# One item sequence for the quantizing stage, and the head weight products moved into it

## What was changed

The quantizing stage becomes one sequence of 50 items of at most 512 columns (22 weight chunks, 16 token tiles, and the four down chunks in three pieces each); all copies out of PSUM are ScalarE's. The products of the 16 heads are made in the same sequence, one head about every three items, with two buffers for loaded weights and for results. Their rounded parts and rests go to DRAM, `B` too, and latent attention loads `B` during its first batch. What is left of the preparation stage does the tokens and the context alone, with its statistics batch by batch. The semaphores of a stage are cleared by SyncE in the stage that follows it, in ranges, in place of a block between the two; the 5 squares that opened the quantizing stage now stand between its items.

```diff
+        PIECES = ((0, 4), (4, 8), (8, FC))
+        DOWN = N + NT
+        ALL = DOWN + KC * len(PIECES)
         LAG = 2
-        TOPS = ((0, 6), (6, 14), (14, N))
-        TOPS_AT = {4: 1, 11: 2}
...
-        def keep_chunk(kind, c, copy):
-            if kind is DOWN:
-                for b, (x, y) in enumerate(((0, 8), (8, FC))):
-                    ins = copy(w_dT[:, x:y, c * P:(c + 1) * P], ps_t[:, 2 * (c % 2) + b, :(y - x) * P].rearrange("p (c n) -> p c n", n=P))
-            else:
-                out = qT[:, c, :, :] if kind is TOKENS else w_guT[:, :, c * P:(c + 1) * P]
-                ins = copy(out, ps_t[:, c % 4, :D].rearrange("p (c n) -> p c n", n=P))
-            ins.then_inc(kept[keeper(kind, c)], 1)
+        TOPS = ((0, 2), (2, 7), (7, 14), (14, N))
+        SCALES_AT = N + 9
...
+        def piece(o):
+            c, i = divmod(o - DOWN, len(PIECES))
+            return (c, *PIECES[i])
+        def source(o):
+            if is_weight(o):
+                return raw[:, o, :], inv, o
+            if is_token(o):
+                return raw[:, o - N, :], tok_inv, o - N
+            c, x, y = piece(o)
+            return raw_d[:, c, x * P:y * P], inv, N + c
+        def target(o):
+            if is_weight(o):
+                return w_guT[:, :, o * P:(o + 1) * P]
+            if is_token(o):
+                return qT[:, o - N, :, :]
+            c, x, y = piece(o)
+            return w_dT[:, x:y, c * P:(c + 1) * P]
+        def blocks(o):
+            return KC if o < DOWN else piece(o)[2] - piece(o)[1]
+        def part(a, o):
+            return a[:, o % SLOTS, :blocks(o) * P]
...
+        def reuse(eng, sem, o):
+            after(eng, sem, o - SLOTS + 1)
+        def head_at(o):
+            k = (o - 1) * H // (ALL - 7)
+            return k if 0 <= k < H and (o < 2 or (o - 2) * H // (ALL - 7) < k) else None
...
+            def store_scales():
+                sp.wait_ge(scaleT_done, 1)
+                sp.dma_start(scale_dram, scaleT[:]).then_inc(scale_stored, 16)
+            def load_scales():
+                sp.wait_ge(scale_stored, 16)
+                sp.dma_start(scale_rows[:], scale_dram.rearrange("(o c) p -> o (c p)", o=1).broadcast_to([P, (N + KC) * P])).then_inc(rows_loaded, 16)
+            def load_mid(k):
+                sp.dma_start(mid_weights[:, k % 2, :], d["head_weights"][k // 2][:, (k % 2) * HEAD_WIDTH:(k % 2) * HEAD_WIDTH + MID_WIDTH]).then_inc(mid_loaded[k % 2], 16)
+            def load_out(k):
+                sp.dma_start(out_weights[:, k % 2, :], d["head_weights"][k // 2][:, (k % 2) * HEAD_WIDTH + MID_WIDTH:(k % 2 + 1) * HEAD_WIDTH]).then_inc(out_loaded[k % 2], 16)
...
+            clear_stale(sp)
+            for k in range(H):
+                if k + 2 < H:
+                    sp.wait_ge(b_mm, k + 1)
+                    load_out(k + 2)
+                    sp.wait_ge(a_mm, k + 1)
+                    load_mid(k + 2)
+                sp.wait_ge(b_lo, k + 1)
+                sp.dma_start(scr["b"][k], b_parts[:, k % 2].rearrange("p a n -> p (a n)").bitcast(F32)).then_inc(b_stored[k % 2], 16)
+                if k % 2:
+                    sp.wait_ge(a_lo, k // 2 + 1)
+                    sp.dma_start(scr["a"][k // 2], a_parts[:].rearrange("p a c h r -> p (a c h r)").bitcast(F32)).then_inc(a_stored, 16)
+                if k == H - 4:
+                    store_scales()
+                if k == H - 3:
+                    load_scales()
             sp.wait_ge(rows_loaded, 16)
+            for s in range(2):
+                sp.wait_ge(b_stored[s], 16 * HP)
...
+            def keep_mid(k):
+                act.wait_ge(mid_mm, k + 1)
+                after(act, a_mm, k - 1)
+                act.activation(mid[:, k % 2, :], ps_m[:, :R], ACT.Copy).then_inc(mid_done, 1)
+            def keep_out(k):
+                act.wait_ge(b_mm, k + 1)
+                after(act, b_stored[k % 2], 16 * (k // 2))
+                act.activation(b_parts[:, k % 2, 0, :], ps_b[:, k % 2, :], ACT.Copy).then_inc(b_hi, 1)
+            def keep_queries(i):
+                act.wait_ge(a_mm, 2 * i + 2)
+                after(act, a_stored, 16 * i)
+                act.activation(a_parts[:, 0], ps_a[:], ACT.Copy).then_inc(a_hi, 1)
+            def heads(o):
+                if (k := head_at(o - 2)) is not None:
+                    keep_mid(k)
+                if (k := head_at(o - 3)) is not None:
+                    keep_out(k)
+                if (k := head_at(o - 5)) is not None and k % 2:
+                    keep_queries(k // 2)
...
+            scale_item(0)
+            for o in range(ALL + LAG):
+                if o + 1 < ALL:
+                    scale_item(o + 1)
+                heads(o)
+                if 5 <= o < 5 + SQUARE_LAG:
+                    square(NT - SQUARE_LAG + o - 5)
+                if o >= LAG:
+                    keep_item(o - LAG)
         @block.tensor
...
+            def head_mid(k):
+                pe.wait_ge(mid_loaded[k % 2], 16 * (k // 2 + 1))
+                after(pe, mid_done, k)
+                w = mid_weights[:, k % 2, :]
+                for c in range(QC):
+                    ins = pe.matmul(ps_m[:, :R], w[:, c * P:(c + 1) * P], w[:, QC * P + c * R:QC * P + (c + 1) * R], start=(c == 0), stop=(c == QC - 1))
+                ins.then_inc(mid_mm, 1)
+            def head_out(k):
+                pe.wait_ge(out_loaded[k % 2], 16 * (k // 2 + 1))
+                after(pe, b_lo, k - 1)
+                pe.matmul(ps_b[:, k % 2, :], out_weights[:, k % 2, :DC], out_weights[:, k % 2, DC:], start=True, stop=True).then_inc(b_mm, 1)
+            def head_queries(k):
+                pe.wait_ge(mid_done, k + 1)
+                if k % 2 == 0:
+                    after(pe, a_lo, k // 2)
+                for c in range(KC):
+                    ins = pe.matmul(ps_a[:, c, k % 2, :], mid_weights[:, k % 2, QC * (P + R) + c * P:QC * (P + R) + (c + 1) * P], mid[:, k % 2, :], start=True, stop=True)
+                ins.then_inc(a_mm, 1)
...
+            def heads(o):
+                if (k := head_at(o)) is not None:
+                    head_mid(k)
+                if (k := head_at(o - 1)) is not None:
+                    head_out(k)
+                if (k := head_at(o - 3)) is not None:
+                    head_queries(k)
...
+            for o in range(ALL):
+                heads(o)
+                pe.wait_ge(rounded, o + 1)
+                reuse(pe, kept, o)
+                if o == SCALES_AT:
+                    pe.wait_ge(scales, 3 * len(TOPS) + 1)
+                    pe.transpose(ps_st, scale[:], identf[:])
+                for k in range(blocks(o)):
+                    ins = pe.transpose(ps_t[:, o % SLOTS, k * P:(k + 1) * P], q[:, o % SLOTS, k * P:(k + 1) * P], ident_b[:])
+                ins.then_inc(turned, 1)
...
+            def keep_out_rest(k):
+                dve.wait_ge(b_hi, k + 1)
+                dve.tensor_tensor(b_parts[:, k % 2, 1, :], ps_b[:, k % 2, :], b_parts[:, k % 2, 0, :].bitcast(F32), ALU.subtract).then_inc(b_lo, 1)
+            def keep_queries_rest(i):
+                dve.wait_ge(a_hi, i + 1)
+                dve.tensor_tensor(a_parts[:, 1], ps_a[:], a_parts[:, 0].bitcast(F32), ALU.subtract).then_inc(a_lo, 1)
+            def heads(o):
+                if (k := head_at(o - 4)) is not None:
+                    keep_out_rest(k)
+                if (k := head_at(o - 6)) is not None and k % 2:
+                    keep_queries_rest(k // 2)
+            def shift_item(o):
+                dve.wait_ge(scaled, o + 1)
+                dve.wait_ge(sized, o + 1)
+                dve.scalar_tensor_tensor(part(v, o), part(big, o), SUBNORMAL_ROUNDER, part(v, o), ALU.max, ALU.add).then_inc(shifted, 1)
...
+            def round_item(o):
+                dve.wait_ge(shifted, o + 1)
+                reuse(dve, turned, o)
+                dve.scalar_tensor_tensor(part(q, o), part(big, o), SUBNORMAL_ROUNDER, part(v, o), ALU.max, ALU.subtract).then_inc(rounded, 1)
...
+            weight_tops(1)
+            for o in range(ALL + 3):
+                if o == 4:
+                    weight_tops(2)
+                if o == 11:
+                    weight_tops(3)
+                if o == NT:
+                    token_tops(0)
+                if o == N - 3:
                     token_tops(1)
-                    dve.wait_ge(tok_maxima, 2)
-                    dve.tensor_scalar(tok_scale[:], tok_top[:], 1.0 / FP8_MAX, None, ALU.mult).then_inc(tok_scales, 1)
...
-            dve.wait_ge(rstd_done, 1)
-            dve.tensor_tensor(out_scale[:], tok_scale[:], rstd[:], ALU.mult).then_inc(tok_scales, 1)
+                    make_token_scales()
+                if o == N + 2:
+                    variances()
+                if o == N + 5:
+                    down_tops()
+                if o == N + 12:
+                    output_scales()
+                if o < ALL:
+                    shift_item(o)
+                if 0 < o <= ALL:
```

(201 more changed lines are left out.)

286 lines of the change are left out of this document (58 added, 228 removed).

## What the kernel has to compute

```python
x = x + _L0_xattn_ref(ctx_512, ctx_512, masks, _layernorm(x), ...)     # masked attention
x = x + _L0_ffn_ref(_layernorm(x), w_gate, w_up, w_down, idx_up, idx_down)
x = x + _L1_xattn_ref(_layernorm(x), ctx_512, Wq, w_kc_q, w_kc_kv, W_qr, W_kr, Wo)
x = x + _L1_ffn_ref(_layernorm(x), ...)                                # routed experts

# _L0_ffn_ref: weights and tokens are quantized, row by row
w_scale = max(abs(W), axis=1) / 448.0
qw = fp8(W / w_scale)

# _L1_xattn_ref, for each of 16 heads
q_big = (hidden_q @ Wq.T)[h] @ w_kc_q[h]        # 128 -> 384
q_r = q_big @ W_qr[h]                           # 384 -> 64
k_r = kv_rope @ W_kr[h]
ctx_c = softmax(q_r @ k_r.T) @ kv_rope
out = (ctx_c @ w_kc_kv[h].T) ... @ Wo.T
```

## Baseline

| | |
|---|---|
| median of 3 runs | 1366.34 us (1365.0 to 1368.33) |
| the profiled execution | 1366.9 us, span 1365.1 us |
| TensorE busy | 1118.6 us, 82% of the span |
| VectorE busy | 970.1 us, 71% |
| ScalarE busy | 692.2 us, 51% |
| GpSimd busy | 425.0 us, 31% |
| mean granted clock of TensorE | 0.899 of full speed |

### Its profile

The page is one execution under the profiler, slowest core; times in us unless marked ns, Lnnn a source line. Parts: engine busy times, 40 slices in busy tenths (PEclk is TensorE's granted clock), DMA queues, the critical chain, the costliest instruction groups (busy, mean ns, idle before and its releaser), DMA issues. The chain is left out here.

```text
span 1365.1 us, 18968 instructions
## 1 busy us (share of the span) xinstructions
PE 1118.6 (82%) x5589; PEld 840.9 (62%) x5605; DVE 970.1 (71%) x1908; ACT 692.2 (51%) x1359; POOL 425.0 (31%) x395
## 2 busy tenths in 40 slices
PE   5421358887677478999999999999999999948998
PEld 2111134443465356888888888888888888737886
DVE  6899759999653257777777777777777777538885
ACT  4874736666142156565655556565556555312211
POOL 3550023544610034333433333333433333200000
PEclk8855569998777589999999999999999999978999
DMA  8400140000399662326343252433433331051001
GB/s 289 138 1 0 51 151 1 31 32 31 123 346 320 212 165 78 94 57 178 79 132 96 70 157 85 118 94 100 138 104 107 104 82 31 2 208 41 32 31 47
DMA packets 70908, 141.80 MB, mean 104 GB/s; under 512 B 8237, under 2 KB 36679, under 8 KB 69575
## 3 DMA queue, kind: packets, MB, share of 16 engines
q1 hardware_dynamic: 67943, 131.20, 31.4%
q0 software_dynamic: 2912, 9.96, 2.3%
HBM read 77.16 MB, written 30.42 MB: 79 GB/s over the span
## 5 line engine op out<-in xcount | busy, mean ns | idle before, releaser
L1282 POOL TENSOR_TENSOR l_prob<-l_prob,l_rinv 128x512 f32<-128x512 f32 x256 | 266.7, 1042 | 502.4 <-DVE l_rinv L1445 502.4
L1404 ACT ACTIVATE l_pT<-l_psp 128x512 fp32r<-128x512 f32 x256 | 153.4, 599 | 238.6 <-PE l_psp L1324 238.6
L1337 PE MATMUL l_psc<-l_pT,l_kv 128*128 128x512 f32 x768 | 240.9, 422 | 0.0
L1453 DVE TENSOR_REDUCE l_nmax<-l_pss 128x1 f32<-128x512 f32 x256 | 174.9, 683 | 63.0 <-PE l_pss L1317 60.4
L1457 DVE TENSOR_TENSOR l_pT<-l_psp,l_pT 128x512 fp32r<-128x512 f32 x256 | 176.6, 690 | 57.7 <-ACT l_pT L1404 57.0
L1352 PE MATMUL l_pso<-out_w,l_cT 128*128 (+1 forms) x768 | 208.8, 395 | 3.1 <-DVE l_acc L1470 3.1
L1409 ACT ACTIVATE l_prob<-l_pss,l_nmax 128x512 f32<-128x512 f32 x256 | 175.5, 686 | 46.7 <-DVE l_nmax L1453 41.4
L1352 PEld LDWEIGHTS l_pso<-out_w,l_cT 128*128 128x128 f32 x768 | 143.8, 188 | 38.9 <-DVE l_acc L1470 4.9
L1324 PE MATMUL l_psp<-ident,l_prob 128*128 128x128 f32 x1024 | 156.1, 275 | 10.4 <-POOL l_prob L1282 10.2
L1317 PE MATMUL l_pss<-l_kst,l_qst 128*128 128x512 f32 x512 | 161.1, 396 | 2.7 <-DMA l_kst<-l_kpair 1.5
L1324 PEld LDWEIGHTS l_psp<-ident,l_prob 128*128 128x128 f32 x1024 | 124.2, 140 | 55.8 <-POOL l_prob L1282 27.8
(11 more groups left out here) (201 smaller groups left out, 1772.0 us busy)
## 6 DMA issues: line engine op xcount, KB each, us to landing
l_kst<-l_kpair SPq DMA_DIRECT2D x128, 256.0 KB, 4.4
l_aw<-s_a SPq DMA_DIRECT2D x32, 512.0 KB, 3.2
p_w<-in_head_weights SPq DMA_DIRECT2D x8, 1728.0 KB, 10.8
s_xT<-p_xT SPq DMA_DIRECT2D x16, 512.0 KB, 8.3
l_xT<-s_xT SPq DMA_DIRECT2D x16, 512.0 KB, 7.2
x_res<-in_x SPq DMA_DIRECT2D x4, 1024.0 KB, 11.9
s_x<-x_res SPq DMA_DIRECT2D x4, 1024.0 KB, 4.4
s_a<-p_a SPq DMA_DIRECT2D x8, 512.0 KB, 8.0
```

The source lines that it names most:

```text
L1282: pool.tensor_tensor(prob[:, j % 4, :], prob[:, j % 4, :], rinv[:, j % 4:j % 4 + 1].broadcast_to([P, S]), ALU.mult).then_inc(normed, 1)
L1337: ins = pe.matmul(ps_c[:, slot, :], kv[:, x, c, :], pT[:, slot, y, c, :], start=(c == 0 and m == 0), stop=(c == TPB - 1 and m == 2))
L1404: act.activation(pT[:, (at // 4) % 2, 0, :, (at % 4) * P:(at % 4 + 1) * P], ps_p[:, at % 2, :].rearrange("p (c n) -> p c n", n=P), ACT.Cop ...
L1453: dve.tensor_reduce(nmax[:, j % 4:j % 4 + 1], ps_s[:, j % 2, :], AX_X, ALU.max, negate=True).then_inc(max_done, 1)
```

## Timing with the edit

Change in run time: -2.6%.

The changed kernel takes 1330.71 us (median, 1328.41 to 1333.93) against 1366.98 us for the kernel before (1365.0 to 1368.33). The ratio is 0.9737, with a 95% interval of 0.9711 to 0.9764: faster by 36 us. The profiled execution has a span of 1327.5 us against 1365.1 us, 37.6 us less, at a mean granted clock of 0.916 against 0.899.

The account below looks back on a forecast made before the run. Transfers with each step's TensorE chain bound the preparation stage, and full VectorE and ScalarE would bound the quantizing stage. 1366 - 50 + 24 - 5 + 1 = 1336 us, 8 times in 10 between 1314 and 1354.

Parts of the forecast that it names:

- The preparation would lose 50 us: Preparation stage: bound by transfers with each step's chain through TensorE, it falls from about 110 us to 60, gaining 50 us.
- What is left would be VectorE's, about 42 us and some waits: Preparation stage without heads: VectorE's normalizing, rests, statistics and context take about 42 us, plus some waits on transposes.
- about 40 us, 14 MB at 357 GB/s: Preparation stage without heads: some 14 MB of stores remain, taking about 40 us at 357 GB/s.
- The quantizing stage would grow by 24 us, since ScalarE and VectorE would both be full: Quantizing stage: two full engines waiting in strict order, with TensorE at half clock, make it about 24 us longer.
- ScalarE's work had been put at 41 us more: Quantizing stage: copies, squares and smaller pieces add about 41 us to ScalarE, bringing it to 115 to 120 us.
- TensorE at half clock was the strongest way to a slower kernel: Quantizing stage: slow head products delay transposes, growing it 60 us or more, kernel about 1372 us; slower given chance 0.03.
- Clearing in the next stage would give 5 us: Stage boundaries: clearing semaphores inside the next stage saves about 1 us at each, 5 us in all.
- Loading `B` in latent attention would cost 1 us: Latent attention: loading `B` during its first batch costs about 1 us, as the DMA engines have room there.

## Looking back

### Why the prediction was right, and where its reasons were not

The forecast was 1336 us (1314 to 1354), and 1330.7 us was measured. The main cause of the gain: the products of 16 heads and their loads left the preparation stage (109.7 us, DMA share 0.80), where they were two limits side by side, and went into the quantizing stage, where TensorE was busy 28.7 of 122.1 us and the DMA share was 0.04. The preparation stage lost 51.1 us, the quantizing stage became 20.4 us longer, and 6.9 us came from the rest, most of it at the boundaries.

**The preparation would lose 50 us.** It lost 51.1. The reason given, transfers together with the chain of each step, holds as a pair and only as a pair. With the loads cut in the kernel before, the stage fell by 6.8 us; with the products taken out and all transfers kept, by 13.1 us; with both gone, by 34.1 us, to 75.6 us. Two limits lay side by side: with the loads cut the stage still took 103 us, with the products gone 97 us. The last 17 us, down to the 58.6 us of the changed kernel, were not isolated, and their cause is open. Among what differs: 8 stores of `A` (512 KB each, 4.2 MB, an estimate of 13.7 us at the 306 GB/s of the stage without products and loads) are gone, as is ScalarE's writing of zeros in that run; the stores of the context go through SyncE and not GpSimd; and the statistics are made batch by batch, so that the first normalized tile is begun 6.5 us after the stage begins, where it was 14.0 us in the kernel before.

**What is left would be VectorE's, about 42 us and some waits.** VectorE's work was nearly right (38.9 us) and the limit was not. By the trace the stores hold the stage from 382 us to its end: VectorE is busy 30.6 of 44 us while the DMA share is 0.90 at 273 GB/s, ScalarE waits 8.8 us for stores of token tiles, and VectorE for ScalarE as long. After VectorE's last work, at 422.8 us, another 8.9 us pass in which only stores are under way. No run took these stores out, so this is read and not tested. The forecast had put them at about 40 us, 14 MB at 357 GB/s; at 273 GB/s the same bytes are 51 us (an estimate). That the whole came out near 60 us is in part luck. The rate of 357 GB/s was read where head weights were loaded beside the stores: the mean packet of that stage was 1335 bytes (29.64 MB in 22210 packets), and it is 746 bytes in the changed one (15.23 MB in 20402); no run shows whether that is why the rate fell. Windows of the changed kernel:

```profile
373.00:382.00 9.00, 1.51 (x6) 1.12 (x7) 8.35 (x23) 0.60 (x1) 8.57 (x10) 0.55 0.59 175
382.00:426.00 44.00, 17.97 (x76) 12.99 (x74) 30.58 (x59) 14.14 (x24) 12.31 (x12) 0.62 0.90 273
```

**The quantizing stage would grow by 24 us, since ScalarE and VectorE would both be full.** It grew by 20.4 us, and this is the step that failed: the size came out near by luck, the reason is wrong. (Its old length was also put at 115 us; it was 122.1.) ScalarE is busy 104.8 us and VectorE 108.4 us of 142.5. ScalarE's work had been put at 41 us more and is 29.8 us more; the 5 squares were among the 41 us, though this stage had them before. Three runs split the growth. Without any head products the stage takes 109.4 us, so the single sequence alone gains 12.7 us, of which the forecast had nothing. Some 5 us of them are the end of the stage: the output scales, a chain of VectorE and GpSimd, stood alone there, and from the last copy to the next stage 5.3 us passed; now they are made between the items and it is 0.3 us. With the head products and loads of only 16 columns it takes 121.2 us: the head work itself costs 11.8 us. The remaining 21.3 us come with the full loads, and most of them are head weights that come late. The sum is -12.7 + 11.8 + 21.3 = 20.4 us. TensorE stood 29.7 us waiting for them, with the transposes of the next items behind it. The bytes are not the main cause: with the same bytes and buffers, but the columns that the first product reads loaded again as soon as that product has read them, the wait fell to 7.3 us, the stage to 124.6 us (17.9 of the 21.3 us) and the kernel to 1310.2 us. The forecast had counted work and never asked when a load may be issued: the buffer came back only after the last of three products, and the trace of the changed kernel shows, for one head, the load issued at 171.37 us, TensorE ready at 172.7 us, and the weights there at 175.6 us.

The Trainium skill's page "DMA: Bandwidth & Descriptors" (section "Anatomy of one DMA — SWDGE (gpsimd) path") describes the time of a DMA issued from GpSimd as a fixed part of about 2.0 us and a part by its bytes, at 436 GB/s. This case's loads, on SyncE's queue, agree in shape only: those of 16 columns (8 KB) into `w_midweights` landed in 1.7 us (median), those of 544 KB in 4.3 us, where the page's figures give an estimate of 3.3 us. Other traffic counts too: in the preparation stage without products, loads of 8 KB took 4.6 us (median) among the stores, at a DMA share of 0.79 over the stage.

**TensorE at half clock was the strongest way to a slower kernel.** It did not come about. With the head products the granted clock in the quantizing stage rose from 0.50 (the 1.2 GHz level throughout) to a mean of 0.67, and to 0.73 with the short loads. TensorE was busy 87.9 us there and not 28.7 us; without head products in the changed kernel it was busy 30.0 us and the clock stayed at 0.50.

**Clearing in the next stage would give 5 us.** With that alone the kernel before ran at 0.9935 of its time (0.9912 to 0.9957), about 9 us, or 7.2 us by the medians; in the changed kernel all but the two rebuilt stages lost 6.9 us. The term was somewhat small: 3.0 us of it stand between latent attention and the experts (5.5 us from VectorE's last work to the first issue, then 2.5), where 1 us had been put.

**Loading `B` in latent attention would cost 1 us.** Nothing is seen of it: the stage takes 744.7 us against 745.3, and 744.7 too in the kernel before with the clears alone.

### What to carry to other kernels

When work moves into a stage with idle engines, ask of each of its loads when the buffer comes free and how long before its use the load can be issued, not only whether the bytes fit; here loads that land in 4.3 us were issued, in the head looked at, 1.3 us before TensorE wanted them, and splitting the load by which product reads it first took 17.9 us back with no more memory. Where a stage has a full DMA share and a long chain at once, an experiment that removes one of them can show little (6.8 and 13.1 us here, where both gave 34.1); remove both before calling either harmless. A total that comes out right does not bear out its terms: read each stage again.

### What the runs showed of the hardware

In the kernel before with the head products of the preparation taken out, a GpSimd memset of 128x16384 float32 (13.77 us) held up VectorE: two `tensor_scalar` instructions, 0.54 us each in the median, took 14.96 us beside it, one of them 14.5 us. With the zeros written by ScalarE instead, the stage took 96.6 us and not 102.5. The Trainium skill's page "SBUF — State Buffer" (section "Who interferes with whom") says that a VectorE instruction in a two-port mode and GpSimd take one pair of ports in turn, each for a whole instruction, whoever issues first, and that `tensor_scalar` can be in such a mode when its operands allow it. The trace agrees in the length: the long instruction ends at 432.54 us, 0.28 us after the memset. That it was in such a mode, no run here shows, and the order is open: its record begins 0.45 us before that of the memset, and GpSimd's spans are rough.
